# The second pair's stacked queries and keys made on TensorE, later embeddings copied by VectorE, and a new table of steps, in a transformer block with eight images per core

## Chip, cores and metric

The kernel runs on all 8 cores of one Trainium2 chip, each core with its own eight of the 64 images; no core waits for another. The metric is the device time of the slowest core, in microseconds (us); less is better.

## The reference, cut to what matters

A block of a vision transformer with width 256, on 64 images of 196 patches plus one class token (197 rows, padded to 198):

```python
h = tok(x)                       # patches (768 numbers) @ W.T + b + pos   ("embed")
h = concat([cls_tok, h], axis=1)
n = layernorm(h)
q, k, v = split(n @ w_qkv.T)     # 16 heads of 16 numbers
attn = stablemax3(q @ k.T / 4)   # subtracts the row maximum, a cubic, a sum
h = h + (attn @ v) @ w_out.T + b_out
n = layernorm(h)
h = h + ffn(n)                   # 4 experts, each 256 -> 1024 -> 256, relu; all are computed,
                                 # and a gate u = sigmoid(n @ Wu + bu) weighs them by position
```

All products are wanted at float32 precision.

## The kernel before

**Precision.** Most products are split in three: both operands are cut into a high and a low part in the type fp32r, and TensorE makes high*high, high*low and low*high (`three`, lines 1028, 1029 and 1030). The embedding, the means and the weighting of v run as plain float32, which takes two matmul instructions each.

**Tiling.** A core treats its eight images as four pairs, numbered 0 to 3; a pair is 2*198 = 396 columns of [128 partitions, 2 blocks]. For each pair the small steps run in this order: `embed` (two of them, one per block of 128 features), `mean` and `var` (first layer norm), `q`, `k`, `v`, 16 `low` steps (scores, to find each row's extreme), two `lowT` (the extremes are turned to rows, and `carry` writes them by DMA as extra rows into `q_st`), 16 `gap` steps (scores again, with the extreme subtracted by those extra rows), four `weigh` steps, `out`, the second layer norm's `mean` and `var`, and `z` (gate). Then come the pair's 32 FFN units: `up(c)` and `down(c)`, six matmuls each. `low(f, k)` means step number k of pair f. The small steps of pairs 1 to 3 are laid between the units of the pair before, so that TensorE has work while the other engines deal with scores.

**The stacks.** Scores contract 48 rows per head, in the tiles `q_st` and `k_st`: high, low and high parts of a head's 16 numbers one under another. For pair 0 the rows are put there by TensorE: `rows_of_heads` (steps `qs` and `ks`, four of each) multiplies `qc_h`, `qc_l`, `ka_h`, `ka_l` with a choosing matrix of zeros and ones (`choose`), four matmuls a step (lines 1103 and 1104), and ScalarE copies the result from PSUM to the stack (`rows_to_stack`, lines 643 and 645). For pairs 1 to 3 SyncE does it by DMA: `stack` (line 403) issues 6 transfers for each of `q_st` and `k_st`, 198 KB each. The stacks have one buffer. So `stack` for pair f first waits for `gap_done` of all 16 `gap` steps of pair f-1, and `low(f, 0)` waits for all 12 transfers.

**Order.** Nothing is scheduled at run time. A table, `SCHEDULE`, gives each step a place (a number g), and each engine's program runs through g = 0, 1, 2, ... and issues what belongs to that place or, by the table `AFTER`, to a place some numbers earlier. A place takes no time by itself; it only sets the order in each engine's queue. `FFN_FROM` is the place of each pair's first `up`. All engines execute in order, so an instruction that waits holds all behind it. Small steps share four pairs of PSUM banks until place `ALONE`, then two (plus those of the FFN); a step that takes a bank waits until the one before was read (`read_when`).

**Dummies.** While the second layer norm of pair 0 runs there is little to multiply. `meanwhile` (line 1037) then issues matmuls whose results nobody reads: 2 before `mean(0,1)`, 5 before `var(0,1)` and 22 inside `up(0)`, in small groups, each behind a wait for the next link of the layer norm's chain. Their number is fixed.

**FFN weights.** GpSimd cuts the weights into high and low parts early on, stores them in HBM (`w_halves`), and SyncE loads them per unit into a ring of 6 slots (`wf`); the first loads are issued at place `FILL_RING`.

**Embedding.** `h_of` on ScalarE (lines 599 and 600) adds the bias to the embedding in PSUM and writes `h`, with the class token in two columns.

## Time and profile before

| | us |
|---|---|
| median of 3 runs | 553.1 (551.0 to 554.86) |
| the profiled execution, its own time | 551.48 |
| its span, core 7 (the slowest) | 549.6 |
| spans of cores 0 to 7 | 549.3, 549.0, 546.5, 547.5, 546.7, 546.5, 546.1, 549.6 |

Times within the trace are counted from the first instruction of core 7. PE is TensorE, DVE VectorE, ACT ScalarE, POOL GpSimd, SPq the queue of SyncE; `PEclk` is the clock that TensorE was granted, in tenths (or as a share) of full speed. In a line of the timeline, the brackets at the end hold the engine's idle time before the group, and what ended it.

### The profile page before, as it was taken

What the parts mean: (1) busy time and instruction counts of PE and PEld (TensorE: products, weight loads), DVE (VectorE), ACT (ScalarE), POOL (GpSimd) and SP (SyncE); (2) the same over time, 40 slices, a digit from 0 to 9 for tenths busy, and PEclk for the clock granted to TensorE, in tenths of its full rate; (3) what the DMA queues carried; (4) which work ended last, traced back from release to release, by engine and by line L of the source; (5) the groups of instructions that cost most, each with busy time, mean ns of one, the idle gap of its engine ahead of it and who ended that gap; (6) DMA issues with size and microseconds to landing.
All of it is one profiled execution on the core that took longest, in us unless ns stands there. A gap on an engine that the chain in (4) does not pass through costs nothing.

```text
span 549.6 us, 8877 instructions; the slowest of 8 cores (546.1 to 549.6 us)
## 1 busy us (share of the span) xinstructions
PE 502.1 (91%) x3013; PEld 418.7 (76%) x3013; DVE 348.7 (63%) x575; ACT 294.7 (54%) x423; POOL 276.8 (50%) x269
## 2 busy tenths in 40 slices
PE   5798969795889999999799999999999999999995
PEld 2376556553678798887588898978889899999995
DVE  2348565752788767657997756488876854773212
ACT  0334277960237478833367769433688855322241
POOL 2137999960043345998233634342455545556652
PEclk9886656676788899999969999999999999999999
DMA  7865778899034454896455558983676665887761
GB/s 166 240 214 185 226 227 239 235 264 290 0 118 150 119 174 123 178 223 192 145 139 172 177 173 164 185 269 104 197 233 178 180 211 174 224 269 241 243 193 31
DMA packets 64011, 102.56 MB, mean 187 GB/s; under 512 B 22112, under 2 KB 24800, under 8 KB 63968
## 3 DMA queue, kind: packets, MB, share of 16 engines
q1 hardware_dynamic: 54416, 76.56, 50.1%
q0 software_dynamic: 6720, 25.17, 15.1%
q10 hardware_dynamic: 2832, 0.28, 0.4%
q8 instruction: 25, 0.41, 0.3%
q14 instruction: 18, 0.15, 0.1%
HBM read 76.00 MB, written 18.48 MB: 172 GB/s over the span
## 4 chain that ended last, share of the span: by engine, by line
PE 75%; DVE 13%; issue 5%; ACT 3%; POOL 1%; DMA 1%; SPq 0%; DVEq 0%; ACTq 0%; POOLq 0%
PE ps L1028 19%; PE ps L1029 17%; PE ps L1030 17%; PE ps L1060 6%; PE ps L1126 5%; PE ps L1164 5%; DVE lows L830 4%; DVE probs L842 2%; PE ps L1078 2%; PE ps L1053 1%; DMA x<-in_xT 1%; PE ps L1071 1%; ACT probs L663 1%; DVE ez L896 1%; POOL h L560 1%
## 5 line engine op out<-in xcount | busy, mean ns | idle before, releaser
L555 POOL TENSOR_TENSOR hid_l<-hid,hid_h 128x396 fp32r<-128x396 f32 x128 | 140.7, 1103 | 207.1 <-DVE hid_h L922 169.4
L707 ACT ACTIVATE hid<-ps,b1s 128x396 f32<-128x396 f32 x128 | 75.8, 592 | 134.0 <-PE ps L1030 133.7
L1028 PE MATMUL ps<-xn_h,wf 128*128 128x396 f32 x256 | 96.1, 375 | 1.4 <-issue 1.4
L1028 PE MATMUL ps<-hid_h,wf 128*128 128x396 f32 x256 | 94.0, 367 | 0.6 <-POOL hid_l L555 0.6
L1029 PE MATMUL ps<-xn_l,wf 128*128 128x396 f32 x256 | 89.4, 349 | 0.0
L1030 PE MATMUL ps<-xn_h,wf 128*128 128x396 f32 x256 | 89.3, 349 | 0.0
L1029 PE MATMUL ps<-hid_l,wf 128*128 128x396 f32 x256 | 88.6, 346 | 0.0
L1030 PE MATMUL ps<-hid_h,wf 128*128 128x396 f32 x256 | 88.5, 346 | 0.0
L842 DVE SCALAR_TENSOR_TENSOR probs<-probs,ps 99x792 f32<-99x792 f32 x64 | 61.3, 975 | 24.2 <-ACT probs L663 23.9
L830 DVE TENSOR_REDUCE lows<-ps 99x4 f32<-99x788 f32 x64 | 59.8, 969 | 13.0 <-PE ps L1126 13.0
L922 DVE CAST hid_h<-hid 128x396 fp32r<-128x396 f32 x96 | 40.0, 422 | 42.5 <-ACT hid L707 42.3
L663 ACT ACTIVATE probs<-ps 99x792 f32<-99x792 f32 x64 | 51.6, 829 | 12.2 <-PE ps L1126 12.0
L1028 PEld LDWEIGHTS ps<-xn_h,wf 128*128 128x128 f32 x256 | 49.5, 193 | 7.5 <-issue 3.2
L1028 PEld LDWEIGHTS ps<-hid_h,wf 128*128 128x128 f32 x256 | 48.8, 191 | 7.7 <-issue 4.2
L1029 PEld LDWEIGHTS ps<-xn_l,wf 128*128 128x128 f32 x256 | 49.9, 195 | 0.8 <-issue 0.4
L671 ACT ACTIVATE probs<-probs 99x1584 f32<-99x1584 f32 x32 | 48.7, 1529 | 2.7 <-DVE probs L842 2.7
L1030 PEld LDWEIGHTS ps<-xn_h,wf 128*128 128x128 f32 x256 | 49.7, 194 | 0.0
L1029 PEld LDWEIGHTS ps<-hid_l,wf 128*128 128x128 f32 x256 | 49.0, 191 | 0.6
L677 ACT ACTIVATE probs<-probs 99x1584 f32<-99x1584 f32 x32 | 48.8, 1529 | 0.3
L1030 PEld LDWEIGHTS ps<-hid_h,wf 128*128 128x128 f32 x256 | 48.9, 191 | 0.0
L536 POOL TENSOR_TENSOR wf<-stage,wf 128x512 fp32r<-128x512 f32 x32 | 43.4, 1355 | 2.6
L1126 PEld LDWEIGHTS ps<-k_st,q_st 48*99 48x99 f32 x256 | 17.8, 186 | 31.3 <-issue 14.1
(119 smaller groups left out, 783.2 us busy)
## 6 DMA issues: line engine op xcount, KB each, us to landing
wf<-w_halves SPq DMA_DIRECT2D x232, 256.0 KB, 3.5
w_halves<-wf POOLq DMA_DIRECT2D x12, 1024.0 KB, 6.4
stage<-in_w POOLq DMA_DIRECT2D x16, 512.0 KB, 9.2
w_halves<-wf POOLq DMA_DIRECT2D x8, 512.0 KB, 5.7
x_odd<-in_xT SPq DMA_DIRECT2D x2, 1188.0 KB, 9.3
q_st<-qc_h SPq DMA_DIRECT2D x12, 198.0 KB, 7.3
k_st<-ka_h SPq DMA_DIRECT2D x12, 198.0 KB, 8.9
out_rows<-rows SPq DMA_DIRECT2D x28, 52.0 KB, 2.0
```

The costliest lines, as they stand in the source:

```text
L536: nc.gpsimd.tensor_tensor(half_in_ring(piece, 2 * second + 1), raw_of_piece(piece, second), half_in_ring(piece, 2 * second).bitcast(F32), ...
L555: nc.gpsimd.tensor_tensor(hid_l[:, c % H_RING], hid[:, c % H_RING], hid_h[:, c % H_RING].bitcast(F32), ALU.subtract).then_inc(hidl_ready, 1)
L663: nc.scalar.activation(probs[:, (16 * b + k) % P_RING].rearrange("p (j r) s -> p j (r s)", j=2), banks(("gap", b, k))[0:HB, :, 0:N], ACT.S ...
L671: nc.scalar.activation(part, part, ACT.Ln, bias=6.0).then_inc(ln_ready, 1)
L677: nc.scalar.activation(part, part, ACT.Exp, scale=-1.0).then_inc(probs_ready, 1)
L707: nc.scalar.activation(hid[:, c % H_RING], ps[:, U0 + c % 2, 0:N], ACT.Relu, bias=b1s[:, expert_of(c), c % FB:c % FB + 1]).then_inc(hid_re ...
L830: nc.vector.tensor_reduce(out=to, in_=banks(("low", f, k))[0:HB, :, 0:N].rearrange("p j (r s) -> p j r s", r=2)[:, :, :, 0:S], op=ALU.min, ...
L842: nc.vector.scalar_tensor_tensor(out=part, in0=part, scalar=3.75, in1=banks(("gap", b, k))[0:HB, :, 0:N], op0=ALU.add, op1=ALU.mult).then_ ...
L1028: mm(place, wh, mh, start=start, stop=False)
L1029: mm(place, wh, ml, start=False, stop=False)
L1030: return mm(place, wl, mh, start=False, stop=stop)
L1126: ins = mm(place[0:left_cols[1] - left_cols[0], par, r * SP:(r + 1) * SP], lhs, right[part, head, o, right_cols[0]:right_cols[1]], start=T ...
```

## The change

- The steps `qs` and `ks` exist for pairs 0 and 1 (`ON_PE = 2`); the `stack` transfers are left for pairs 2 and 3 only. `rows_of_heads` and `rows_to_stack` take the pair as an argument, and `rows_to_stack` waits for `gap_done` of the pair before. `low` of pair 1 waits for the row copies it needs (`rows_there`), two steps at a time, and no longer for all transfers.
- `choose` ([128, 4, 4, 128]) becomes `choose_two` ([128, 4, 144]) and `choose_one` ([128, 4, 160]), read at a shifted column; the order of the key parts is low, high, high, in `stack` as well.
- `h_of` of pairs 2 and 3 is done by VectorE.
- All places are new, and four entries of `AFTER`, `FFN_FROM`, `ALONE`, `FILL_RING` and `CUT_BEHIND`.

```diff
-        FFN_FROM, ALONE, FILL_RING = (189, 267, 335, 406), 143, 168
+        FFN_FROM, ALONE, FILL_RING = (195, 271, 339, 410), 142, 138
-        AFTER = {"squares": (2, 1), "root": (2, 0), "xn high": (6, 4), "sum": (3, 3), "centre": (1, 0), "spread": (1, 0), "normal rows": (3, 3), "xn low": (7, 4), "gate product": 5,
+        AFTER = {"squares": (2, 1), "root": (2, 1), "xn high": (6, 7), "sum": (4, 3), "centre": (1, 0), "spread": (1, 0), "normal rows": (3, 2), "xn low": (7, 4), "gate product": 4,
-        CUT_BEHIND = 2
+        CUT_BEHIND = 1
-            {"embed": (17, 28), "mean": (57, 172), "var": (69, 179), "qs": (79, 79, 81, 81), "ks": (80, 82, 84, 86), "k": (77,), "q": (76,),
-             "v": (109,), "low": (83, 87, 87, 87, 89, 89, 89, 89, 90, 91, 92, 94, 97, 97, 98, 109), "lowT": (91, 110),
-             "gap": (96, 96, 96, 96, 98, 111, 111, 112, 118, 122, 123, 124, 124, 126, 126, 141), "weigh": (111, 123, 141, 165),
-             "out": (170,), "z": (194,)},
-            {"embed": (74, 74), "mean": (79, 246), "var": (90, 253), "k": (136,), "q": (121,), "v": (166,), "stack k": (159,),
-             "stack q": (145,), "low": (171, 173, 177, 179, 188, 188, 190, 192, 196, 199, 203, 203, 208, 208, 209, 211), "lowT": (194, 213),
+            {"embed": (36, 42), "mean": (54, 178), "var": (58, 183), "qs": (70, 72, 81, 81), "ks": (68, 74, 77, 79), "k": (65,), "q": (67,),
+             "v": (97,), "low": (75, 77, 77, 77, 83, 83, 83, 83, 84, 84, 84, 87, 92, 92, 92, 97), "lowT": (84, 100),
+             "gap": (90, 90, 90, 90, 91, 101, 101, 102, 111, 124, 125, 128, 128, 131, 132, 139), "weigh": (101, 126, 139, 167),
+             "out": (174,), "z": (200,)},
+            {"embed": (63, 63), "mean": (68, 252), "var": (85, 258), "qs": (140, 175, 187, 193), "ks": (156, 170, 185, 194), "k": (129,),
+             "q": (124,), "v": (180,), "low": (175, 177, 180, 182, 195, 197, 197, 199, 202, 205, 209, 209, 214, 214, 215, 216),
...
-            {"embed": (92, 94), "mean": (197, 320), "var": (209, 328), "k": (220,), "q": (237,), "v": (243,), "stack k": (239,),
-             "stack q": (241,), "low": (247, 247, 248, 249, 250, 250, 252, 252, 253, 254, 254, 256, 259, 271, 282, 282), "lowT": (255, 286),
-             "gap": (269, 270, 273, 274, 276, 279, 285, 287, 293, 295, 299, 303, 303, 305, 306, 307), "weigh": (280, 294, 308, 313),
...
+            {"embed": (89, 89), "mean": (203, 324), "var": (215, 332), "k": (226,), "q": (243,), "v": (249,), "stack k": (244,),
+             "stack q": (244,), "low": (253, 253, 254, 255, 256, 256, 257, 257, 258, 259, 259, 261, 265, 276, 287, 287), "lowT": (260, 290),
+             "gap": (273, 274, 277, 278, 280, 283, 289, 291, 297, 299, 303, 307, 307, 309, 310, 311), "weigh": (284, 298, 312, 317),
...
+        ON_PE = 2
+        def transfers(f):
+            return STACKING * (f + 1 - ON_PE)
+        def rows_embedded(f, m):
+            return (h_ready, at(f, 2, m + 1)) if f < 2 else (h_by_vector, at(f - 2, 2, m + 1))
...
-            tiles, dst, ready, done = (((qc_h, qc_h, qc_l), q_st, ql_ready, q_stacked), ((ka_h, ka_l, ka_h), k_st, kl_ready, k_stacked))[which]
+            tiles, dst, ready, done = (((qc_h, qc_h, qc_l), q_st, ql_ready, q_stacked), ((ka_l, ka_h, ka_h), k_st, kl_ready, k_stacked))[which]
...
-            def rows_to_stack(which, k):
+            def rows_to_stack(which, f, k):
                 o, quad = divmod(k, 2)
-                act.wait_ge(rows_done[which], k + 1)
-                place = banks((("qs", "ks")[which], 0, k))[:, :, 0:N]
+                act.wait_ge(rows_done[which], at(f, 4, k + 1))
+                wait(act, gap_done, at(f, 16, 0))
+                place = banks((("qs", "ks")[which], f, k))[:, :, 0:N]
...
+            def h_of(f, m):
+                dve.wait_ge(emb_done, at(f, 2, m + 1))
+                nc.vector.tensor_copy(two(h[:, f, m, 0:N])[:, :, 0], cls_c[:, m:m + 1].broadcast_to((P, 2)))
+                nc.vector.tensor_scalar(two(h[:, f, m, 0:N])[:, :, 1:SP], two(banks(("embed", f, m))[:, 0, 0:N])[:, :, 1:SP], bias_e[:, m:m + 1],
+                                        None, ALU.add).then_inc(h_by_vector, 1)
...
-                    mm(place[:, r, 0:N], choose[:, 2 * which, head, :], high[:, o, :], start=True, stop=False)
-                    ins = mm(place[:, r, 0:N], choose[:, 2 * which + 1, head, :], low_[:, o, :], start=False, stop=True)
+                    mm(place[:, r, 0:N], choose_two[:, head, first_two:first_two + P], high[:, o, :], start=True, stop=False)
+                    ins = mm(place[:, r, 0:N], choose_one[:, head, first_one:first_one + P], low_[:, o, :], start=False, stop=True)
...
-                if f == 0:
+                if f < ON_PE:
                     for there in rows_there:
-                        pe.wait_ge(there, 2 * o + k % 2 + 1)
+                        pe.wait_ge(there, at(f, 4, 2 * o + k % 2 + 1))
                 else:
-                    pe.wait_ge(k_stacked, STACKING * f)
-                    pe.wait_ge(q_stacked, STACKING * f)
+                    pe.wait_ge(k_stacked, transfers(f))
+                    pe.wait_ge(q_stacked, transfers(f))
```

From the places, TensorE's order around the change, old and new (`w` is weigh, `e` embed):

```
before: gap(0,15) w(0,2) e(3,1) w(0,3) v(1) out(0) low(1,0) mean(0,1) low(1,1..2) var(0,1) low(1,3..5) up(0)
after:  gap(0,15) w(0,2) qs(1,0) ks(1,0) w(0,3) ks(1,1) e(3,1) out(0) qs(1,1) low(1,0..1) mean(0,1) v(1)
        low(1,2..3) var(0,1) ks(1,2) qs(1,2) qs(1,3) ks(1,3) low(1,4) up(0)
```

## Rows read from the trace of the kernel before

**Rows 1.** The page, busy time of TensorE, and granted clock in 40 slices.

```profile
PE 502.1 (91%) x3013; PEld 418.7 (76%) x3013; DVE 348.7 (63%) x575; ACT 294.7 (54%) x423; POOL 276.8 (50%) x269
PEclk9886656676788899999969999999999999999999
```

**Rows 2.** Busy time by stretch: PE, PEld, DVE, ACT, POOL, then granted clock and DMA.

```profile
120.00:140.00 20.00, 11.72 (x53) 9.35 (x52) 8.51 (x16) 2.58 (x6) 0.00 (x0) 0.63 0.84 266
160.00:180.00 20.00, 18.03 (x103) 15.00 (x104) 17.82 (x28) 13.81 (x16) 6.10 (x6) 0.81 0.52 160
...
250.00:285.00 35.00, 30.08 (x166) 23.77 (x165) 32.18 (x44) 14.78 (x22) 15.01 (x15) 0.86 0.56 160
```

**Rows 3.** Timeline of TensorE, from the last weighings of pair 0 to low(1,0).

```profile
111.28 6.52 PE L1060 MATMUL ps<-x_odd,wtok 128*128 128x396 f32 x12
117.73 1.84 PE L1164 MATMUL ps<-probs,v 99*32 99x198 f32 x32
119.50 0.39 PE L1028 MATMUL ps<-wa_h,xn_h 128*99 128x256 f32 x1
...
124.83 0.51 PE L1028 MATMUL ps<-at_h,wa_h 128*128 128x396 f32 x1 [1.92 <-DVE at_l L871]
...
134.47 0.65 PE L1126 MATMUL ps<-k_st,q_st 48*99 48x198 f32 x4 [5.63 <-issue]
```

**Rows 4.** Queue of SyncE: first and last of pair 1's stack transfers, and landing of k_st's.

```profile
105.86 4.31 SPq L403 DMA_DIRECT2D q_st<-qc_h  x4
...
115.64 1.21 SPq L403 DMA_DIRECT2D k_st<-ka_h  x2
...
DMA to landing us min/median/max: 11.4/13.8/18.1
```

**Rows 5.** Timeline of TensorE: neighbours of the same kind in three stretches.

```profile
38.67 0.37 PE L1103 MATMUL ps<-qc_h,choose 128*128 128x396 f32 x1
38.87 0.37 PE L1104 MATMUL ps<-qc_l,choose 128*128 128x396 f32 x1
...
102.36 0.53 PE L1030 MATMUL ps<-xn_h,wa_l 128*128 128x396 f32 x1
102.69 0.53 PE L1028 MATMUL ps<-xn_h,wa_h 128*128 128x396 f32 x1
...
196.03 0.34 PE L1030 MATMUL ps<-hid_h,wf 128*128 128x396 f32 x1
196.20 0.34 PE L1028 MATMUL ps<-hid_h,wf 128*128 128x396 f32 x1
```

**Rows 6.** Timeline of TensorE: dummies before mean(0,1), var(0,1) and in up(0), first real matmul.

```profile
135.05 1.02 PE L1037 MATMUL ps<-wa_h 128*128 128x396 f32 x2
...
139.35 2.02 PE L1037 MATMUL ps<-wa_h 128*128 128x396 f32 x5 [0.24 <-DVE lows L830]
...
144.48 4.76 PE L1037 MATMUL ps<-wa_h 128*128 128x396 f32 x22
149.08 0.49 PE L1028 MATMUL ps<-xn_h,wf 128*128 128x396 f32 x1
```

**Rows 7.** Timeline of ScalarE: two row copies, q's copy, pair 0's last exponential, an embedding copy.

```profile
40.55 1.54 ACT L645 ACTIVATE q_st<-ps 128x792 fp32r<-128x792 f32 x2
...
96.31 0.83 ACT L628 ACTIVATE qc_h<-ps 128x792 fp32r<-128x792 f32 x1 [1.65 <-PE ps L1030]
...
115.56 1.52 ACT L677 ACTIVATE probs<-probs 99x1584 f32<-99x1584 f32 x1
...
117.95 0.57 ACT L600 ACTIVATE h<-ps,small 128x394 f32<-128x394 f32 x1
```

**Rows 8.** Timeline of VectorE: behind out(0), the sum for mean(0,1), and behind var(0,1).

```profile
128.95 1.17 DVE L877 SCALAR_TENSOR_TENSOR h<-ps,small,h 128x396 f32<-128x396 f32 x2 [4.26 <-PE ps L1030]
130.15 0.57 DVE L785 TENSOR_TENSOR sq<-h 128x396 f32<-128x396 f32 x1
...
142.57 0.57 DVE L798 TENSOR_SCALAR rt<-ps 128x396 f32<-128x396 f32 x1 [1.77 <-PE ps L1078]
```

More of the change, by code:

```diff
@@ L90, in vit_block @@
         lt_l = sb("lt_l", [H, N], F32R)
-        with nc.sbuf_tensor("choose", [P, 4, 4, P], F32R) as choose:
-            pass
         probs = sb("probs", [HB, P_RING, 4, SP])
@@ L105, in vit_block @@
         stage = sb("stage", [P, 2, 2, CHUNK])
-        with nc.sbuf_tensor("x_odd", [P, 2, KT, SP], F32) as x_odd:
+        with nc.sbuf_tensor("x_odd", [P, 2, KT, SP], F32) as x_odd, nc.sbuf_tensor("choose_two", [P, 4, P + HD], F32R) as choose_two, \
+                nc.sbuf_tensor("choose_one", [P, 4, P + 2 * HD], F32R) as choose_one:
             pass
@@ L147, in vit_block @@
         h_ready = sem("h_ready")
+        h_by_vector = sem("h_by_vector")
         hs_ready = [sem(f"hs_ready{i}") for i in range(2)]
@@ L250, in vit_block @@
-            {"embed": (92, 94), "mean": (197, 320), "var": (209, 328), "k": (220,), "q": (237,), "v": (243,), "stack k": (239,),
-             "stack q": (241,), "low": (247, 247, 248, 249, 250, 250, 252, 252, 253, 254, 254, 256, 259, 271, 282, 282), "lowT": (255, 286),
-             "gap": (269, 270, 273, 274, 276, 279, 285, 287, 293, 295, 299, 303, 303, 305, 306, 307), "weigh": (280, 294, 308, 313),
-             "out": (318,), "z": (340,)},
-            {"embed": (115, 158), "mean": (281, 389), "var": (288, 394), "k": (300,), "q": (310,), "v": (317,), "stack k": (308,),
-             "stack q": (311,), "low": (321, 321, 323, 323, 324, 325, 325, 326, 326, 327, 327, 328, 331, 332, 334, 337), "lowT": (330, 341),
-             "gap": (338, 342, 344, 344, 349, 351, 353, 355, 357, 360, 360, 365, 368, 371, 372, 374), "weigh": (356, 365, 374, 380),
-             "out": (387,), "z": (410,)},
+            {"embed": (36, 42), "mean": (54, 178), "var": (58, 183), "qs": (70, 72, 81, 81), "ks": (68, 74, 77, 79), "k": (65,), "q": (67,),
+             "v": (97,), "low": (75, 77, 77, 77, 83, 83, 83, 83, 84, 84, 84, 87, 92, 92, 92, 97), "lowT": (84, 100),
+             "gap": (90, 90, 90, 90, 91, 101, 101, 102, 111, 124, 125, 128, 128, 131, 132, 139), "weigh": (101, 126, 139, 167),
+             "out": (174,), "z": (200,)},
@@ L258, in vit_block @@
+            {"embed": (103, 173), "mean": (285, 394), "var": (292, 398), "k": (303,), "q": (313,), "v": (320,), "stack k": (313,),
+             "stack q": (315,), "low": (325, 325, 327, 328, 328, 329, 329, 330, 330, 331, 331, 332, 334, 337, 339, 342), "lowT": (333, 346),
+             "gap": (342, 345, 348, 348, 353, 355, 357, 359, 361, 364, 364, 369, 372, 375, 376, 378), "weigh": (360, 369, 378, 384),
+             "out": (391,), "z": (411,)},
         )
@@ L624, in q_high @@
                 act.wait_ge(q_done, f + 1)
-                if f == 1:
-                    act.wait_ge(rows_done[0], 4)
-                wait(act, q_stacked, STACKING * (f - 1))
+                if 0 < f <= ON_PE:
+                    act.wait_ge(rows_done[0], 4 * f)
+                if f > ON_PE:
+                    act.wait_ge(q_stacked, transfers(f - 1))
                 nc.scalar.activation(qc_h[:], banks(("q", f, 0))[:, :, 0:N], ACT.Copy, scale=-float(HD) ** -0.5).then_inc(qh_ready, 1)
@@ L729, in _ @@
                 for f, m in of_kind(g - 1, "embed"):
-                    h_of(f, m)
+                    if f < 2:
+                        h_of(f, m)
                 for f, _ in of_kind(g - 1, "q"):
@@ L737, in _ @@
                 for which, kind in ((1, "ks"), (0, "qs")):
-                    for _, k in of_kind(g - 1, kind):
-                        rows_to_stack(which, k)
+                    for f, k in of_kind(g - 1, kind):
+                        rows_to_stack(which, f, k)
                 for which, kind in ((1, "stack k"), (0, "stack q")):
@@ L955, in _ @@
                         first = STACK * half + HD * level
-                        ins = nc.vector.tensor_copy(choose[:, i, :, first:first + HD], source[:, :, half, :])
-                ins.then_inc(choose_ready, 1)
+                        ins = nc.vector.tensor_copy(tile[:, :, first:first + HD], source[:, :, half, :])
+            ins.then_inc(choose_ready, 1)
             for g in places:
@@ L973, in _ @@
                     low(f, k)
+                for f, m in of_kind(g - 1, "embed"):
+                    if f >= 2:
+                        h_of(f, m)
                 for x_ in ended_experts(g - 1):
```

31 lines of the change are left out of this document (18 added, 13 removed).

## The prediction

> **What bounds the kernel now.** I read the page first. TensorE is busy for 91% of the span, and the granted clock is full from about slice 14 on, but 0.5 to 0.7 of full before [rows 1]. So behind 193 us each saved microsecond of TensorE is a microsecond of the time, while ahead of it there is idle time to be had. The busy times by stretch say where: 120 to 140 has 11.72 us of TensorE in 20 [rows 2]. The timeline of TensorE names the holes there [rows 3]: 1.92 us before `out(0)`, which waits for the last attention rows, and 5.63 us before `low(1,0)`, at 134.47. The trace gives "issue" for the latter, but the code leaves one candidate: the wait for the 12 stack transfers. The queue of SyncE agrees: they are issued from 105.86 (just behind the last `gap` of pair 0) to 115.64, and k_st's took 11.4 to 18.1 us to land, which for the last reaches 134 [rows 4]. The stall does more harm than its length, since all engines of the layer norm's chain stand behind it: VectorE had the sum for `mean(0,1)` ready at 130.7 [rows 8], but the step sits behind `low(1,0)` in TensorE's queue and its two dummies began at 135.05 [rows 6].
>
> The price of a matmul of 396 columns is its distance to the next, not its duration [rows 5]: 0.20 us at 38 us, 0.33 us in the stretches at the low level (1.2 GHz, granted clock 0.5), 0.18 us behind 193 us at full clock.
>
> **The change part by part.** I follow core 7 from `gap(0,15)` to the first real matmul of `up(0)`, now at 149.08 [rows 6]. Behind it the order is the same as before with one `low` more, and TensorE is the bound.
>
> (a) *Up to weigh(0,3), now 117.73.* This weighing waits for the last exponential of ScalarE, which began at 115.56 [rows 7], so ScalarE bounds this piece. It loses two embedding copies there (about 0.6 us each by the row at 117.95) and a wait of 1.65 us for `q(1)` [rows 7], because `gap(0,9)` now comes ahead of `q(1)`. It gains one row copy ahead of the last logarithm, 0.77 us by 1.54 for two [rows 7]. That is 0.77 - 1.2 - 1.65 = -2.1. Earlier reordering may give up to 2 us more, and the new waits inside may eat it all: -4 to +1, I take -2.
>
> (b) *weigh(0,3) to out(0).* The embedding `e(3,1)` ran ahead of weigh(0,3), for 6.52 us [rows 3], under cover of ScalarE's work. Now only two row steps (8 matmuls, 1.6 us) stand there, the rest turns idle, and the embedding goes behind weigh(0,3), where it covers the wait for the attention rows. Before, v(1) and the 1.92 us stall filled 119.50 to 124.83, 5.3 us [rows 3]. After, `ks(1,1)` with 4 x 0.20 to 0.33 and the embedding with 5.2 to 6.5 make 6.0 to 7.8. So +0.7 to +2.5; I take +1.5.
>
> (c) *out(0) to mean(0,1).* The 5.63 goes. Next in line is the chain behind `out`: two additions in 1.17 and the sum in 0.57 [rows 8], 1.8 us with gaps. TensorE fills it with `qs(1,1)` (0.8 to 1.3) and two `low` steps of up to 0.65 each [rows 3], 2.1 to 2.6. Before it was 135.05 - 128.84 = 6.2, with 128.84 the end of `out`, 5.63 before 134.47. So -3.6 to -4.1; I take -3.9.
>
> (d) *mean(0,1) to var(0,1).* v(1) now stands here: 124.83 - 1.92 - 119.50 = 3.4 us [rows 3], or 5.6 at the low level by the pitches of [rows 5]. With two `low` steps (0.9) and 5 dummies (1.0 to 1.7 [rows 6]) it is 5.3 to 8.2, against 4 us now: mean(0,1) starts at 136.1 (135.05 + 1.02) and takes about 1.3 by its two matmuls of float32, to 137.4; the 5 dummies end at 141.4 [rows 6]. These 4 us are the chain of centring, squaring and summing. +1.3 to +4.2; I take +1.6.
>
> (e) *var(0,1) to the first real matmul of up(0).* Now 149.08 - 142.5 = 6.6 us [rows 6, 8]: the chain of the layer norm, with 22 dummies in 4.76 us under it [rows 6]. After, `ks(1,2)`, `qs(1,2)`, `qs(1,3)`, `ks(1,3)` put 16 real matmuls ahead, 16 x 0.20 = 3.3, a `low` 0.45, and all 22 dummies are still issued, 4.5: 8.2 us. The dummies are not skipped because the real work is there, so the chain no longer ends last here; TensorE does. +1.6; at the low level 38 x 0.33 + 0.6 = 13.1, +6.5.
>
> (f) *Clock.* The low level stood from 125 to 142 for a good part; mean 0.63 in 120 to 140 [rows 2]. It came behind the idle times. `out` (12 matmuls) took 4.0 us, 2.4 at the pitch of 0.20; mean with its dummies loses about 1 us likewise. If half of that is saved, -1.2. The idle time is not gone, though: part of it moves ahead of weigh(0,3), by (b).
>
> Sum: -2 + 1.5 - 3.9 + 1.6 + 1.6 - 1.2 = -2.4 us at `up(0)`. One `low` more behind it costs +0.4. What is left is time won ahead of 193 us at a pitch of 0.20, given back behind it at 0.18, a factor of 0.88: -2.0 x 0.88 = -1.7.
>
> Added work with cover: all 32 matmuls are in (b) to (e). The other seven of the eight row copies on ScalarE, 0.77 us each, fall where it was almost idle (2.58 us busy in 120 to 140 [rows 2]); cover gone, each would add its 0.8 to (e). `h_of` on VectorE costs 0.57 + 0.15 by a like operation from PSUM [rows 8], four times; the two of pair 2 stand before the gaps, where VectorE waits, and those of pair 3 in front of `out(0)`, also a wait. Without that cover they cost 3 us. The choosing tiles are made while TensorE embeds: nothing. SyncE's queue loses 12 transfers, and what is moved past, the weight loads at `FILL_RING`, comes earlier: nothing, as `up(0)` to `up(3)` use slots filled by GpSimd. GpSimd's queue keeps its order.
>
> *Later stages.* From 250 to 285 TensorE has 30.08 of 35 us, VectorE 32.18 [rows 2]: a second layer norm where VectorE is the bound. Its places close up by two and some entries of `AFTER` by one; the work is the same. I take 0, bounds -3 to +3.
>
> So the span is 549.6 - 1.7 = 547.9. The profiled execution took 551.48, 1.9 over its span, and the median was 553.1, 3.5 over the span. Forecast: 553.1 - 1.7 = **551.4 us**. About 1% (5.5 us) is what a measurement of this kernel can tell from no change.
>
> **Rivals.**
>
> *The dummies and the low clock make TensorE the bound (slower).* Place: (b) to (e). What decides is whether the granted clock stays at the low level from `out(0)` to `up(0)`. Then (a) -2, (b) +2.5, (c) -3.6, (d) +4.2, (e) +6.5 give +7.6, with the `low` +8, times 0.88 = +7: 560. For it: the new idle time of some 3 us before weigh(0,3), and low stretches that followed each idle time here. Against: behind `out(0)` TensorE then has no hole at all. If only (e) is at the low level it is 555. Chance 0.15 for over +1%.
>
> *The stall was worth more than its length (faster).* With the hole gone the low stretches go too, in (d) and (e) and in 250 to 285, where the clock was 0.86 [rows 2]. (a) -4, (b) +0.7, (c) -4.1, (d) +1.3, (e) +1.6, (f) -2.4 give -6.9, +0.4, times 0.88 = -5.7, and the stretch of 250 to 285 gives 3 of its 5 idle us: -8.5, 544.5. For it: TensorE's 8 idle us in 120 to 140 [rows 2], and clock 0.63 beside them. Against: (d) and (e) are then bound by TensorE's own work. Chance 0.25. The Trainium skill (TensorE: Matmul & The Clock Gate, section on HAM oscillation) says that waits for a DMA between bursts of matmuls drop the clock, and that work should be ordered so that TensorE stays busy. The trace agrees, as matmuls of 0.53 us stood behind a hole [rows 5], and by the rule alone (f) would be the -2.4 of this rival; but the same rule speaks against (b), which opens a new hole.
>
> *Nothing arrives (the change only swaps the wait).* The 5.6 us go to 32 matmuls (6.5 us at 0.20) and a mean that is late for other reasons, as VectorE's additional copies come due in 160 to 180, where it is busy for 17.82 of 20 us [rows 2]: +1 to +2, 554.5. Chance 0.15, within 1%.
>
> **How the numbers follow.** Forecast and its neighbours within 1%: 0.45, with the third rival 0.6; faster by over 1% 0.26; slower by over 1% 0.14. The forecast's own bounds, -4.5 to +3, are 548.5 to 556. For 8 in 10 the range goes into both rivals: 545 to 557.
>
> **What would show it.** Right: no `stack` transfers before pair 2; no stall before `low(1,0)`; mean(0,1) starts 2 to 3 us behind the end of `out(0)`; a new hole of 2 to 5 us before weigh(0,3); all 22 dummies back to back and `up(0)` real at 145 to 148; the page's TensorE busy time up by 5 to 7 us. Wrong: `out(0)` later than 127 us; `up(0)` before 143 or behind 150; a changed clock from 120 to 145; in 250 to 285 more or less than 5 idle us. The forecast falls if the cores' layer norms of pair 1 (250 to 285) shift by more than 3 us.

## The result and the profile after

The changed kernel takes 556.73 us in the median (552.91 to 594.33, 20 runs), the kernel before 553.14 beside it. The ratio is 1.005 with an interval of 1.0031 to 1.0068: 0.5% slower, where 0.3% faster was forecast. Two repetitions, on two different chips, gave 0.9983 (0.9952 to 1.0014) and 1.0072 (1.0047 to 1.0097); why they differ is told with the experiments. In some executions one die shows a lower clock and the time is longer (592.5 and 594.33 us here); the ratios, and the means of spans below, leave such executions out. The profiled execution took 554.01 us and its span is 551.9.

First the page of after: busy time of TensorE and VectorE, and the granted clock in 40 slices.

```profile
PE 503.0 (91%) x3045; PEld 420.0 (76%) x3045; DVE 353.6 (64%) x578; ACT 299.3 (54%) x423; POOL 274.8 (50%) x269
PEclk9688666758788999999979999999999999999999
```

It answers to [rows 1]. 32 matmuls more cost TensorE only 0.9 us of busy time; the clock ahead of slice 14 is a little higher (the 14 digits add up to 100, and to 98 before). So the work itself isn't where the time went.

The busy times of the same three stretches as in [rows 2], on core 5, the slowest:

```profile
120.00:140.00 20.00, 17.87 (x86) 13.30 (x84) 11.24 (x20) 4.15 (x7) 0.00 (x0) 0.81 0.23 65
160.00:180.00 20.00, 18.64 (x104) 15.58 (x105) 17.82 (x30) 13.59 (x17) 6.63 (x6) 0.83 0.52 146
250.00:285.00 35.00, 28.17 (x168) 22.19 (x166) 32.87 (x46) 15.02 (x22) 15.75 (x15) 0.93 0.64 163
```

120 to 140 is the picture that the change aims at: TensorE is busy for 17.87 us (11.72 before), the clock is 0.81 (0.63), and the DMA engines' share is 0.23 (0.84), as the stack transfers of pair 1 are gone. The gain must be lost elsewhere.

The timeline of TensorE on core 1 (span 551.7), from weigh(0,3) to the first real matmul of `up(0)`. It answers to [rows 3, 6], with matmuls in the old lines 1028, 1037 and 1126 now in 1053, 1062 and 1152; L1129 and L1130 are the choosing matmuls, L1062 the dummies, L1152 the scores.

```profile
114.53 2.87 PE L1190 MATMUL ps<-probs,v 99*32 99x198 f32 x32 [1.00 <-issue]
...
119.04 5.17 PE L1085 MATMUL ps<-x_odd,wtok 128*128 128x396 f32 x12
123.66 0.74 PE L1053 MATMUL ps<-at_h,wa_h 128*128 128x396 f32 x1
...
127.97 0.91 PE L1152 MATMUL ps<-k_st,q_st 48*99 48x198 f32 x8 [0.52 <-DVE h L897]
129.51 0.70 PE L1062 MATMUL ps<-wa_h 128*128 128x396 f32 x2 [0.62 <-DVE lows L850]
130.04 0.98 PE L1096 MATMUL ps<-sq,mean_w 128*128 128x396 f32 x2
...
135.74 1.30 PE L1062 MATMUL ps<-wa_h 128*128 128x396 f32 x5
136.87 0.98 PE L1103 MATMUL ps<-sq,mean_w 128*128 128x396 f32 x2
...
140.46 0.49 PE L1129 MATMUL ps<-qc_h,choose_two 128*128 128x396 f32 x1 [0.84 <-ACT k_st L656]
...
141.19 0.37 PE L1130 MATMUL ps<-qc_l,choose_one 128*128 128x396 f32 x1
...
144.10 0.47 PE L1152 MATMUL ps<-k_st,q_st 48*99 48x198 f32 x4 [1.73 <-ACT q_st L658]
144.50 4.76 PE L1062 MATMUL ps<-wa_h 128*128 128x396 f32 x22
149.08 0.37 PE L1053 MATMUL ps<-xn_h,wf 128*128 128x396 f32 x1
```

The stall of 5.63 us is gone and mean(0,1) starts at 130.04, yet `up(0)` starts at 149.08, as on core 7 of before [rows 6]. From the end of var(0,1) TensorE waits twice for copies of ScalarE, 0.84 and 1.73 us, and then issues 22 dummies in one piece. What the dummies are meant to cover, the layer norm's chain, is at that moment over. The timelines of ScalarE and VectorE on the same core show it:

```profile
139.51 0.90 ACT L656 ACTIVATE k_st<-ps,one_row 128x792 fp32r<-128x792 f32 x1
140.31 0.82 ACT L658 ACTIVATE q_st<-ps 128x792 fp32r<-128x792 f32 x1
142.46 0.86 ACT L631 ACTIVATE xn_h<-hc 128x792 fp32r<-128x792 f32 x1 [1.33 <-DVE hc L829]
143.23 0.81 ACT L658 ACTIVATE q_st<-ps 128x792 fp32r<-128x792 f32 x1
```
```profile
143.36 0.98 DVE L833 TENSOR_TENSOR xn_l<-hc,xn_h 128x792 fp32r<-128x792 f32 x1 [0.93 <-ACT xn_h L631]
```

The last query rows, those of `qs(1,3)`, were in PSUM at about 141.5, but their copy stands in ScalarE's queue behind `xn_h`, a link of the chain that waits for VectorE. `low(1,4)` doesn't read these rows (it reads those of `ks(1,2)` and `qs(1,2)`, copied by 141.13); it needs the pair of PSUM banks in which they lie, as behind `ALONE` there are two pairs and the steps take them in turn. The wait of 0.84 us is of the same kind: `qs(1,3)` takes the banks of `ks(1,2)`. The dummies stand behind `low(1,4)`. When they start (144.50), `xn_l` (to 144.34) is done: from there to the first real matmul 4.58 us of dummies with nothing left to cover.

On core 5, the slowest, the same stretch ends later still. Its dummies start at 145.91 with a pitch of 0.20 us, fall to 0.33 for some nine of them, take 6.07 us in all, and `up(0)` starts at 151.81. So it is on four of the eight cores with a mean clock near 0.91 that the traced executions of after have (cores 4 and 5 here, 2 and 3 of c0b_after). In before the 22 dummies took 4.6 to 4.8 us on 13 of 16 traced cores, and 5.9 to 6.9 on three.

To see the whole span, I counted the matmuls of the trace off against the order of the places and so dated the steps. The table has the distances in us between starts of steps ("e": end of the step; `mean(0,1)` starts with its two dummies), first as means of cores 0 and 1 of both profiled executions, whose mean granted clocks are alike (0.90 and 0.91). The last column is the same difference over all traced cores near 0.91, twelve of before (with b0_before) and eight of after (with c0b_after).

| from, to | before | after | difference | difference, all cores near 0.91 |
|---|---|---|---|---|
| start, mean(0,0) | 18.5 | 17.5 | -1.0 | 0.0 |
| mean(0,0), weigh(0,3) | 96.7 | 95.9 | -0.8 | -2.7 |
| weigh(0,3), out(0) | 7.1 | 9.1 | +2.0 | +2.5 |
| out(0), mean(0,1) | 9.3 | 5.8 | -3.5 | -4.0 |
| mean(0,1), var(0,1) e | 7.6 | 8.3 | +0.7 | +0.9 |
| var(0,1) e, up(0) e | 8.1 | 12.6 | +4.5 | +5.0 |
| up(0) e, up(12) | 42.4 | 40.9 | -1.5 | -0.6 |
| up(12), out(1) | 52.2 | 51.2 | -1.0 | -1.2 |
| out(1), up(32) | 26.1 | 26.7 | +0.6 | +0.6 |
| up(32), up(64) | 112.6 | 112.1 | -0.5 | +0.6 |
| up(64), up(96) | 90.9 | 91.9 | +1.0 | +0.4 |
| up(96), last `down` e | 71.0 | 72.8 | +1.8 | +1.9 |

Two pieces stand out in both columns: +4.5 (or +5.0) behind var(0,1), and +1.8 behind up(96), where nothing was expected. The second shows in the groups of TensorE's waits, 465 to 495 us, core 1, first before, then after:

```profile
L1028 PE MATMUL ps<-hid_h,wf 128*128 128x396 f32 x27 | 9.4, 348 | 0.6 <-POOL hid_l L555 0.6
```
```profile
L1053 PE MATMUL ps<-hid_h,wf 128*128 128x396 f32 x24 | 8.4, 352 | 2.0 <-POOL hid_l L565 2.0
```

`FFN_FROM` of pair 3 is 410 and `z` of pair 3 stands at 411, one place behind; before it was 406 and 410, four behind. So VectorE gets to the gate's work (reciprocals, products) earlier, ahead of `hid_h` casts that FFN units wait for. GpSimd makes `hid_l` from each cast, and TensorE waits for that. e2_gate_later tests it.

### The profile page after: what moved, and what is told of

The parts are those of the page before. It is cut to its first block, busy times and chain, and to the rows that moved or that the text cites. A ratio compares the mean times of both kernels' runs of the same rounds, so it can differ in the third digit from the quotient of the medians.

```text
span 551.9 us, 8946 instructions; the slowest of 8 cores (541.9 to 551.9 us)
## 1 busy us (share of the span) xinstructions
PE 503.0 (91%) x3045; PEld 420.0 (76%) x3045; DVE 353.6 (64%) x578; ACT 299.3 (54%) x423; POOL 274.8 (50%) x269
## 4 chain that ended last, share of the span: by engine, by line
PE 79%; DVE 11%; issue 4%; ACT 3%; POOL 1%; DMA 1%; SPq 0%; DVEq 0%; ACTq 0%; POOLq 0%
PE ps L1053 20%; PE ps L1054 17%; PE ps L1055 17%; PE ps L1085 6%; PE ps L1152 6%; PE ps L1190 4%; DVE lows L850 3%; PE ps L1078 2%; DVE probs L862 2%; PE ps L1062 1%; PE ps L1103 1%; PE ps L1096 1%; PE ps L1129 1%; ACT probs L676 1%; DMA x<-in_xT 1%
## 5 line engine op out<-in xcount | busy, mean ns | idle before, releaser
L1053 PE MATMUL ps<-xn_h,wf 128*128 128x396 f32 x256 | 94.4, 369 | 1.1 <-issue 1.1
L1055 PE MATMUL ps<-xn_h,wf 128*128 128x396 f32 x256 | 88.4, 345 | 0.0
L862 DVE SCALAR_TENSOR_TENSOR probs<-probs,ps 99x792 f32<-99x792 f32 x64 | 61.3, 974 | 18.6 <-ACT probs L676 18.5
L1053 PEld LDWEIGHTS ps<-xn_h,wf 128*128 128x128 f32 x256 | 48.8, 191 | 6.5 <-issue 2.1
L1055 PEld LDWEIGHTS ps<-xn_h,wf 128*128 128x128 f32 x256 | 48.9, 191 | 0.0
L543 POOL TENSOR_TENSOR wf<-stage,ones 128x512 fp32r<-128x512 f32 x32 | 33.8, 1056 | 14.9 <-DVE xn_l L833 14.7
```

Of the source, the lines that this page charges most:

```text
L862: nc.vector.scalar_tensor_tensor(out=part, in0=part, scalar=3.75, in1=banks(("gap", b, k))[0:HB, :, 0:N], op0=ALU.add, op1=ALU.mult).then_ ...
L1053: mm(place, wh, mh, start=start, stop=False)
L1055: return mm(place, wl, mh, start=False, stop=stop)
```

## Experiments

Kernels measured on one chip share its runs of the kernel before, and a ratio is always to those; there were three chips, 1 to 3; that of the first comparison is not on record. In the diffs, `-` is the changed kernel if nothing else is said.

**The kernels unchanged: twice after, once before.**

> The changed kernel as it is, once more, as the yardstick for its neighbours on the same chip. Both theories: 1.003 to 1.007 of the kernel before, 555 to 558 us. What it tells besides: whether the spans of single cores fall into groups again (542 to 544 us at a mean granted clock of 0.95, and 550 to 555 at 0.91), as in the first runs of the changed kernel.

> The kernel before, unchanged, for its trace by core: the time is 1.000 of itself. If its cores too show a granted clock of 0.95 here, its stretch from the sum of the first mean to weigh(0,3) should shrink from 97 us to about 93, as in the changed kernel (96 to 92), and its stall ahead of low(1,0) should grow, since the stack transfers land at their own pace while TensorE gets there sooner: from 4.8 us to 6 or more.

> The changed kernel as it is, once more, beside its variants. So far its ratio to the kernel before was 1.005 in one comparison and 0.998 in another. If the code alone costs time (theory A: var(0,1) to up(0) +4.5 us, tail +1.8 us, against -3.5 us for the mean), it is 0 to 2.5 us over before. If what decides is which cores get the lower granted clock (theory B: cores at a mean of 0.91 have spans 7 to 8 us longer than cores at 0.95, in either kernel), the ratio may come out anywhere from 0.995 to 1.006, but the segments between steps on cores of the same mean clock repeat within 1 us: var to up(0) 12 us, tail 73 us.

Measured: c0_after 0.9983 (0.9952 to 1.0014), b0_before 0.9972 (0.9944 to 0.9999), c0b_after 1.0072 (1.0047 to 1.0097). c0_after came out below the 1.003 to 1.007 expected, and c0b_after, 4.4 us over the kernel before, above what either theory allowed. By b0_before a kernel against itself can differ by 0.3%. The answer to the different signs is in the list of cores, here c0b_after:

```profile
core 0: 548.2 us, clock 0.949
core 1: 541.4 us, clock 0.950
core 2: 555.1 us, clock 0.907
core 3: 551.1 us, clock 0.915
```

Cores mostly come in neighbouring pairs with a mean granted clock near 0.95 or near 0.91, in both kernels, and which pair has which changes from one execution to the next. The chip of c0_after gave nearly all cores 0.95. So I averaged the spans by kind of core (cores of one kind are called like cores below) over the executions that count in the ratios (in brackets the number of spans):

| chip | kernel | cores near 0.95 | cores near 0.91 |
|---|---|---|---|
| 1 | before | 541.6 (256) | |
| 1 | after | 542.3 (96) | |
| 1 | e1_no_dummies | 539.1 (88) | |
| 1 | e1b_low_behind | 542.8 (88) | |
| 1 | e2_gate_later | 540.4 (96) | |
| 2 | before | 543.1 (56) | 548.5 (120) |
| 2 | e7_before_no_dummies | 545.1 (23) | 550.1 (57) |
| 2 | e3_stack_dma | 554.1 (16) | 555.9 (32) |
| 2 | f1_both | 538.1 (22) | 546.2 (18) |
| 3 | before | 541.6 (25) | 548.9 (127) |
| 3 | after | 543.9 (6) | 552.0 (34) |
| 3 | e5_h_by_scalar | 544.8 (14) | 554.8 (26) |
| 3 | e4_mean_first | 539.9 (12) | 546.9 (68) |
| 3 | f2_none | 543.5 (6) | 545.1 (42) |

The changed code is slower on either kind of core, by 0.7 us at 0.95 (chip 1; 2.3 by the six spans of chip 3) and by 3.1 at 0.91 (chip 3). On chip 1 the time was nonetheless lower (546.45 against 548.03), because the metric is the slowest core: the eight spans of an execution of before reach from 536.8 to 546.1 in the mean there, those of after from 540.5 to 544.1. The stack transfers have a part in that. Between the end of `out(0)` and `low(1,0)` 16 cores of before (two profiled executions) have 3.0 to 9.3 us, 24 cores of after (three executions) all 1.3 us, four choosing matmuls included. Two ends of that range in b0_before, core 7 and core 6:

```profile
131.03 0.66 PE L1126 MATMUL ps<-k_st,q_st 48*99 48x198 f32 x4 [9.26 <-issue]
```
```profile
126.89 0.43 PE L1126 MATMUL ps<-k_st,q_st 48*99 48x198 f32 x4 [2.96 <-issue]
```

They aren't all of it: among cores near 0.95 the standard deviation of the span is 3.3 us in before and 1.2 in after (chip 1), 4.1 in e3, which has the transfers, but also 2.7 in e5, which has not.

So theory A, the code alone, holds for the sign in the mean of the cores, and B, the kind of core, has a large part in what a single comparison shows. The pieces repeat, but var(0,1) to the end of up(0) not within 1 us: near 0.91 c0b_after has 12.6 on two cores and 13.9 on the two whose dummies slowed down. b0_before's expectation is met in the mean: on its four cores near 0.95 mean(0,0) to weigh(0,3) takes 94.1 us, and `low(1,0)` starts 7.4 us behind `out(0)`, with 3.0 on one of them.

**e1_no_dummies: none of the 22 dummies in up(0).**

```
-    meanwhile(ps[:, Y0 + 1, 0:N], (vt_ready[1], 1, 3), (lnv_ready[1], 1, 2), (rs_ready[1], 1, 2), ...
+    meanwhile(ps[:, Y0 + 1, 0:N], (vt_ready[1], 1, 0), (lnv_ready[1], 1, 0), (rs_ready[1], 1, 0), ...
```

> The changed kernel without the 22 dummy matmuls inside up(0), whose results nobody reads; the waits stay. Theory A (TensorE's own queue ends last here): the first real matmul of up(0) follows low(1,4) at once, 4.5 us earlier; var(0,1) end to up(0) end 8.1 us for 12.6; the time 3 to 4 us less, so 552.5 to 554. Theory B (the dummies keep the clock up, as the new hole is otherwise long enough for a fall): the granted clock falls to 0.5 in the stretch behind up(0) for some 7 to 10 us, which takes 3 to 4 us back; the time as it was.

Measured: 543.87 us, ratio 0.9934 (0.99 to 0.9968); 539.1 against 542.3 on like cores, -3.2. From var(0,1) to the end of up(0) it is 8.2 us on all eight cores, against 11.9 on most of c0_after, and the pieces behind it are unchanged (37.3 and 50.9 in both). TensorE on core 1:

```profile
139.79 0.42 PE L1152 MATMUL ps<-k_st,q_st 48*99 48x198 f32 x4 [1.92 <-ACT q_st L658]
140.44 0.42 PE L1053 MATMUL ps<-xn_h,wf 128*128 128x396 f32 x1 [0.22 <-issue]
```

`up(0)` follows `low(1,4)` at once. The wait for the copy is still there, and costs nothing, since the chain ends at the same time. On cores near 0.95 this piece took 7.9 us before (three of the four in b0_before), so of the 4.0 us that the change adds there, 3.7 are the dummies. For cores near 0.91 see f1_both.

**e7_before_no_dummies: the same edit in the kernel before.**

> The kernel before without the 22 dummies in up(0). Theory A (there they run under the layer norm's chain, so it is not they but their new place behind low(1,4) that costs): no gain, within 1 us; var(0,1) to the end of up(0) stays at 8 us. Theory B (dummies cost wherever they stand): 3 to 4 us less. If the clock falls in their absence: slower by 1 to 3 us.

Measured: 555.22 us, 1.0024 (0.9996 to 1.0052), and 1.6 to 2.0 us slower on like cores; var(0,1) to the end of up(0) 9.1 instead of 8.0. Before, the dummies lay under the chain. Without them TensorE is idle there (core 4):

```profile
146.64 0.46 PE L1126 MATMUL ps<-k_st,q_st 48*99 48x198 f32 x4 [0.42 <-DVE lows L830]
151.83 0.67 PE L1028 MATMUL ps<-xn_h,wf 128*128 128x396 f32 x1 [4.72 <-DVE xn_l L813]
```

and the first matmul behind the hole takes 0.67 us, where 0.49 stood in [rows 6]. That is mostly the third branch of the expectation, a lower clock, and not B. So a dummy isn't bad in itself; it became bad by where the new order let it begin.

**e1b_low_behind: low(1,4) behind up(0), so that the dummies start under the chain.**

```
-    "low": (175, 177, 180, 182, 195, 197, ...
+    "low": (175, 177, 180, 182, 196, 197, ...
```

> The changed kernel with one number changed: low(1,4) moves from ahead of up(0) to behind it. Theory A (the 22 dummies of up(0) stand behind low(1,4), which waits for a row copy that stands behind xn_high in ScalarE's queue, so they are issued only when the layer norm is through): the dummies begin right behind ks(1,3), 2.1 us earlier, and the first real matmul of up(0) with them; var(0,1) end to up(0) end falls from 12.6 to 10.5 us, the time by some 2 us (0.88 of it). Theory B (the layer norm's chain itself sets up(0)): no change, within 0.5 us.

Measured: 547.64 us, 0.9998 (0.9965 to 1.0031); 542.8 against 542.3 on like cores. var(0,1) to the end of up(0) falls from 11.9 to 9.4, as theory A has it, and the end of up(0) to up(12) rises from 37.3 to 40.4: all is given back, and the 2 us of time that A expected don't come. TensorE on core 4:

```profile
138.09 4.12 PE L1062 MATMUL ps<-wa_h 128*128 128x396 f32 x22
143.22 0.61 PE L1152 MATMUL ps<-k_st,q_st 48*99 48x198 f32 x8
145.26 0.43 PE L1152 MATMUL ps<-k_st,q_st 48*99 48x198 f32 x4 [1.43 <-DVE lows L850]
...
148.93 0.53 PE L1053 MATMUL ps<-xn_h,wf 128*128 128x396 f32 x1
```

The dummies now start right behind the last choosing matmuls and still outlast the chain, whose `xn_l` is done at 140.42, by 1.6 us. Behind `up(0)` three `low` steps now come together, VectorE (0.97 us for each) is late with them, and behind the hole the matmuls stand at the low level of the clock (1.2 GHz), 0.53 us each.

**e2_gate_later: z of pair 3 four places behind FFN_FROM again.**

```
-             "out": (391,), "z": (411,)},
+             "out": (391,), "z": (414,)},
```

> The changed kernel with one number changed: z of pair 3 goes from place 411 back to 414, four places behind its first unit as before the change. Theory A (the gate's work on VectorE, reciprocals and products of 12 us, now comes between the first units' high parts, and down(98) to down(100) wait for them): the 2.0 to 2.2 us of waits for hid_l near 472 to 480 us fall to 0.6, as before, and the last 73 us from up(96) take 71.2; time 1.5 us less. Theory B (the waits there come from elsewhere, the transposes and the last y of pair 2): the waits stay.

Measured: 544.69 us, 0.9946 (0.9919 to 0.9973); 540.4 against 542.3, -1.9. up(96) to the end takes 71.0 us instead of 72.9, and nothing else changes by a like amount: theory A. The same group of waits as above reads, on core 1:

```profile
L1053 PE MATMUL ps<-hid_h,wf 128*128 128x396 f32 x26 | 9.0, 348 | 0.6 <-POOL hid_l L565 0.6
```

**f1_both: e1 and e2 together.**

> The changed kernel without the 22 dummies of up(0) and with z of pair 3 at place 414. The two gains lie in different stretches (130 to 145, 470 to 545), so they should add: 3.7 + 1.9 = 5.6 us below the changed kernel, 0.987 to 0.990 of the kernel before. If the second stretch hides what the first gives (VectorE as the bound of pair 1's low steps), only 2 to 3 us.

Measured: 549.62 us, 0.9934 (0.9904 to 0.9965), short of the 0.987 to 0.990 expected. Against before on the same chip the cores gain 2.3 us at 0.91 and 5.0 at 0.95; against the changed kernel on other chips (551.8 and 552.0 near 0.91) it is 5.6 to 5.8. Both gains are there: var(0,1) to the end of up(0) is 8.4 where it was 12.6 or 13.9, so on cores near 0.91 the dummies are 4.2 to 5.5 us of this piece, and the last piece is 71.1. But here some is given back: the end of up(0) to up(12) takes 42.2 us in the mean, 40.6 in after, with a granted clock of 0.71 on cores 0 and 5 from 145 to 165 us (0.76 to 0.79 on four cores of after). That is theory B of e1, which cores near 0.95 didn't show.

**f2_none: f1_both without the other seven dummies as well.** (`-` is f1_both)

```
-    meanwhile(place[:, 0, 0:N], (h2_ready, 1, 2))
+    meanwhile(place[:, 0, 0:N], (h2_ready, 1, 0))
...
-    meanwhile(place[:, 0, 0:N], (hc_ready[1], 1, 3), (sq_ready[1], 1, 2))
+    meanwhile(place[:, 0, 0:N], (hc_ready[1], 1, 0), (sq_ready[1], 1, 0))
```

> The changed kernel with z of pair 3 at place 414, without the 22 dummies in up(0), and now also without the 2 before mean(0,1) and the 5 before var(0,1). Theory A (dummies only stand in the way; the last of the 5 ended just as var(0,1) began): mean to var and out to mean together 0.5 to 1.5 us shorter than in the changed kernel, var to up(0) at 8.4 us, 5 to 8 us faster than the changed kernel in all. Theory B (the dummies keep the granted clock up): the matmuls behind them run at 0.53 instead of 0.37 us, var to up(0) 10 us or more, and the gain over the changed kernel falls to under 5 us.

Measured: 550.27 us, 0.9934 (0.9913 to 0.9954), the same ratio as f1_both; 7.5 us below the changed kernel beside it (557.79). mean(0,1) to the end of var(0,1) takes 7.3 us instead of 9.2 in f1_both, out(0) to mean(0,1) stays at 5.8, var(0,1) to the end of up(0) is 8.6. This is theory A; the matmuls behind var(0,1) up to `up(0)` kept to 0.49 us and less (core 1):

```profile
137.51 1.10 PE L1103 MATMUL ps<-sq,mean_w 128*128 128x396 f32 x2
138.66 0.49 PE L1129 MATMUL ps<-ka_h,choose_two 128*128 128x396 f32 x1
...
145.53 0.46 PE L1053 MATMUL ps<-xn_h,wf 128*128 128x396 f32 x1 [0.20 <-issue]
```

f1_both and f2_none both beat both kernels. Which of the two is better can't be told: they ran on different chips.

**e3_stack_dma: the new order, but pair 1's stacks by DMA.**

```
-    "qs": (140, 175, 187, 193), "ks": (156, 170, 185, 194),
+    "stack q": (140,), "stack k": (141,),
...
-        ON_PE = 2
+        ON_PE = 1
```

> The changed kernel, its order kept, but pair 1's stacks made by DMA again (transfers at places 140 and 141, the eight steps on TensorE and their row copies out). Theory A (the transfers bind low(1,0), and mean(0,1) stands behind it): the stall ahead of low(1,0) is back with 5 to 8 us, mean(0,1) is 3 to 5 us later; var(0,1) to up(0) falls back from 12 to 8 us since the row steps are gone, which gives 4 of them back; the time within 2 us of the changed kernel. Theory B (the transfers were never the bound): no stall, and the time 5 us less than that of the changed kernel.

Measured: 559.99 us, 1.0129 (1.0102 to 1.0155). On cores near 0.91 that is some 4 us over the changed kernel (555.9 against 551.8 and 552.0), where 2 at most were expected. out(0) to mean(0,1) takes 16.3 us in the mean of the eight cores (10.4 to 19.1), against 5.8 with the stacks on TensorE, and var(0,1) to the end of up(0) falls back to 8.1, as theory A has it. TensorE on core 1:

```profile
138.89 0.98 PE L1152 MATMUL ps<-k_st,q_st 48*99 48x198 f32 x8 [13.69 <-DMA k_st<-ka_h]
```

The stall is about twice what I expected (5.7 to 14.4 us over the cores). In SyncE's queue on that core the first and the last group of the transfers are

```profile
112.74 3.06 SPq L413 DMA_DIRECT2D q_st<-qc_h  x4
...
119.35 5.85 SPq L413 DMA_DIRECT2D k_st<-ka_h  x4
```

that is, 10.7 us later than on the same core of before (102.01), right behind weight loads that `FILL_RING` now places ahead of them (138 instead of 168). With the DMA stacks, out(0) to mean(0,1) takes 9.2 and 10.8 us in the two traced executions of the old order and 16.3 in the new one. So the stacks on TensorE are what makes the new order possible, and the two can't be judged one without the other.

**e4_mean_first: the kernel before, low(1,0) behind mean(0,1).** (`-` is the kernel before)

```
-    "low": (171, 173, 177, 179, ...
+    "low": (173, 173, 177, 179, ...
```

> The kernel before, with low(1,0) moved from place 171 to 173, behind mean(0,1), and nothing else: the stack transfers stay and the stall moves behind the mean. Theory A (the stall did harm by standing ahead of the mean in TensorE's queue): out(0) to mean(0,1) falls from 9 to 5.5 or 6.5 us; the time comes back in part from mean to var, since low(1,0) still waits for the transfers until about 134 us; total 0 to 3 us faster than before. Theory B (the transfers' landing is itself the bound, whatever stands ahead): mean is 3 us earlier but var(0,1) and up(0) stay at their places, total the same within 0.5 us.

Measured: 551.59 us, 0.9969 (0.9945 to 0.9993). out(0) to mean(0,1) falls from 9.2 to 4.2 us, mean(0,1) to the end of var(0,1) rises from 7.6 to 12.3, as means over all cores. The stall only moves (core 1):

```profile
128.61 1.10 PE L1071 MATMUL ps<-sq,mean_w 128*128 128x396 f32 x2 [0.39 <-DVE sq L785]
133.96 0.98 PE L1126 MATMUL ps<-k_st,q_st 48*99 48x198 f32 x8 [4.25 <-issue]
```

Of 5.0 us won, 4.7 are lost in the next piece, nearly as theory B has it. The times are with theory A: 1.8 us faster, and 1.7 and 2.0 on like cores. The trace can't decide, since the stall differs between executions: in b0_before the two pieces together take 18.4 us, here 16.5, in the profile of before 16.8. So the landing of the transfers is most of it, and the mean standing behind the wait is worth between 0.3 and 2 us, which stays open.

**e5_h_by_scalar: h_of of all pairs on ScalarE again.**

```
-                    if f < 2:
-                        h_of(f, m)
+                    h_of(f, m)
```

> The changed kernel with h_of of all pairs on ScalarE again; order and stacks as changed. Prediction (the copies on VectorE are covered): within 0.5 us of the changed kernel in every segment. Theory B (the copies load VectorE where it is the bound, so they cost their 4 x 0.6 us): 1 to 2.5 us faster, seen in the segments from mean(0,1) to up(0) and up(0) to up(12). Theory C (ScalarE's queue is the one in the way of q_st's and k_st's row copies): 0.6 to 2 us slower from out(0) to up(0).

Measured: 559.69 us, 1.0118 (1.0096 to 1.0139), 1.9 us over the changed kernel beside it (557.79) and 2.8 on like cores at 0.91 (0.9 at 0.95). None of the three theories has it right: the loss is in mean(0,0) to weigh(0,3), 98.8 us against 94.6 on cores near 0.91. ScalarE on core 2 of e5:

```profile
89.66 0.21 ACT L609 ACTIVATE h<-small 128x2 f32<-128x2 f32 x1 [3.86 <-PE ps L1081]
89.77 0.57 ACT L610 ACTIVATE h<-ps,small 128x394 f32<-128x394 f32 x1
90.24 1.52 ACT L684 ACTIVATE probs<-probs 99x1584 f32<-99x1584 f32 x1
```

The copy lasts 0.57 us, but it stands in the middle of the attention's logarithms and waits 3.86 us for the embedding's matmuls, and the softmax of pair 0 stands behind it. On VectorE that wait falls where it has little to do: in c0b_after, core 2, it idles 2.69 us ahead of the same copy. This part of the change, one of the smallest in the diff, is worth some 4 us of that piece in this order, and 3 of the span, on cores near 0.91.

## Why the prediction was wrong

The forecast was 551.4 us (545 to 557), the result 556.7: inside the range, on the wrong side of the time before. By the prediction's own steps, with the differences on cores 0 and 1 first. The table's pieces from out(0) to var(0,1) mix the prediction's (c), (d) and (f), so these three are measured between its own ends:

- **(a)** -2 predicted, -0.8 measured on these two cores, and -1.0 more in the loading ahead of mean(0,0); -2.7 over all cores near 0.91. Step right. The mechanism (ScalarE bounds this piece and loses two embedding copies and a wait) is shown by e5, though the price of the copies isn't their 0.57 us each but the 3.86 us wait of one.
- **(b)** +1.5 predicted, +2.0 measured (+2.5 over all), within its bounds. The embedding behind weigh(0,3) took 5.17 to 6.7 us.
- **(c)** -3.9 predicted, -2.4 measured from the end of out(0) to the first dummy (5.3 to 2.9 us), about -3.0 over all cores near 0.91. The stall went as forecast, but it was 4.7 us on these cores and not the 5.63 of core 7, and the work in its place took 2.9 us and not 2.1 to 2.6. Of the claim that "the stall does more harm than its length", since the layer norm's chain stands behind it, e4 leaves 0.3 to 2 us.
- **(d)** +1.6 predicted, +2.1 measured, within its bounds: from the end of the mean to the end of the five dummies it is 5.9 us, and 3.8 before. The table's +0.7 is less, since it holds the mean and var themselves too, which the clock made shorter (0.98 us each, and 1.5 before).
- **(e)** +1.6 predicted, **+4.5 measured: the step that failed.** It had 8.2 us from var(0,1) to the first real matmul of up(0): 16 matmuls 3.3, a `low` 0.45, 22 dummies 4.5, all back to back. On core 1 it is 11.8 (137.32 to 149.08), 3.6 more. The dummies took 4.6 and the `low` 0.4, as forecast. What was left out are two waits for PSUM banks, of which `ALONE` leaves two pairs: 0.84 us ahead of `qs(1,3)`, and 1.9 between the last choosing matmul and `low(1,4)`, whose banks come free with a row copy that stands behind `xn_h` in ScalarE's queue. The other 0.7 to 0.8 is in the 16 matmuls (4.0), whose first in a group takes longer. The prediction put the row copies down as covered, as they "fall where it was almost idle". ScalarE is idle there indeed (busy for 4.15 us in 20); its queue's order made the copy late all the same. The prediction had priced lost cover, at 0.8 us a copy, but not asked where it would be lost. And it took all 22 dummies as due without asking where they would begin: they begin after the chain has ended, so they add their whole length. Without them the waits cost next to nothing: e1 gets back 3.7 of 4.0 us on cores near 0.95, and f1_both 4.2 to 5.5 on cores near 0.91, where this piece had grown by 5.0 in the mean.
- **(f)** -1.2 predicted, -2.4 measured: `out(0)` itself fell from 3.95 to 2.98 us, the mean with its dummies from 2.35 to 1.51, var from 1.52 to 0.98 (-2.2 over all cores near 0.91). The clock rose from 0.63 to 0.81 in 120 to 140. That (c) came 1.5 short and (f) 1.2 over is luck: it hides both in the sum.
- **Later stages**: 0 predicted, +0.4 measured behind up(0), a sum of -3.0 and +3.4 (+1.6 over all cores near 0.91). The -1.5 and -1.0 behind up(0) (-0.6 and -1.2 over all) stay open, and so does a +0.6 behind out(1) that all cores have; the +1.0 from up(64) comes from one of the two cores (+0.4 over all). The +1.8 of `z` at place 411 was readable: the diff has `z` one place behind `FFN_FROM` of pair 3, four before. The prediction looked at pair 1's stretch of 250 to 285 us alone.

With (e) at 12.6 and the tail at +1.8, the prediction's sum turns from -1.7 to +2.6 ((-2.4 + 2.9 + 0.4) x 0.88 + 1.8); measured were +2.3 on these cores and +3.1 on average over the cores near 0.91 of chip 3 (552.0 against 548.9).

**The rivals.** *Slower, by dummies and low clock*: half right. The dummies were the place of the loss, but the clock wasn't at the low level from `out(0)` on (pitch 0.20, clock 0.81); it fell there only in the middle of the dummies and only on half of the cores near 0.91, for 1.3 us, the slowest core among them. What decides is the position of the dummies behind a wait. *Faster*: the clock part came in full, the -2.4 of this rival's (f), and (b) and (e) ate it. The 554.5 of *nothing arrives* was nearest, but not by its mechanism, since VectorE's additional copies gained time (e5). Of the signs named, no stack transfers of pair 1, no stall before `low(1,0)`, the new hole ahead of weigh(0,3) (1.56 and 1.00 us on core 1) and "all 22 dummies back to back" held. "`up(0)` real at 145 to 148" failed (149.08 on core 1), on the slowest core the sign of being wrong came, "behind 150" (151.81), and TensorE's busy time rose by 0.9 us and not by 5 to 7.

**The clock.** The stretch 120 to 140 shows a granted clock of 0.81 where 0.63 stood while the stall was there, and e7 has matmuls of 0.67 us instead of 0.49 behind a hole of 4.72 us. The Trainium skill (TensorE: Matmul & The Clock Gate, section on HAM oscillation) says that waits for a DMA between bursts of matmuls let the clock drop. The first of these rows agrees, and e7, whose wait was for VectorE, shows the same. By that rule alone the change should have gained at `up(0)` too; the order of ScalarE's and TensorE's queues took it.

## What to carry to other kernels

Filler work is priced by when it can start, not by its length: before moving real work ahead of it, follow what that work waits for, queue by queue, and look whether the filler still begins under what it covers. A step can wait for the bank of another as well as for what it reads. An engine's idle share doesn't tell that a small copy is covered; what stands ahead of it in the in-order queue does, and for a copy moved away the gain is the wait that goes with it. Where the slowest of several cores is the metric, compare cores of like clock, and count a transfer's scatter among its costs.
